# Causal linear attention in two 64x64 diagonal blocks, a compact running state, and one VectorE mask over four PSUM banks

## The chip, the cores and the metric

The kernel runs on all 8 cores of one Trainium2 chip, each with its own two sequences. The metric is the device time in microseconds of the slowest core; the kernel before was timed three times (267.37, 267.93, 267.74, median 267.74). Engines by the profile's names: PE is TensorE (PEld its weight loads), DVE is VectorE, ACT is ScalarE, POOL is GpSimd, SP issues most transfers.

## The reference, cut to what matters

```
x = x + layernorm(attention(layernorm(x)));  x = x + layernorm(ffn(layernorm(x)))
attention: q = elu(x Wq')+1, k = elu(x Wk')+1, v = x Wv', 16 heads of 16
  kv_cumsum = cumsum over tokens of k (x) v;  k_cumsum = cumsum of k
  out = (q . kv_cumsum) / max(q . k_cumsum, 1e-6);  out Wo'
ffn: h = gelu(x ternary(W_fc)'), layernorm with w and b, times ternary(W_proj)'
x is 16 x 1024 x 256; hidden width of the ffn 1024; all float32
```

The cumulative sum is what makes the attention causal. In tiles of tokens it is a sum of two parts: what the tokens of this tile give each other (scores k.q, masked by order, times v), and what all tiles ahead give (a state of k (x) v sums, times q).

## The kernel before, in words

Each core has 16 tiles T of 128 tokens, 8 in each of two sequences (`TILES`, `TPB`). Four tiles are a block (`TB`), for which keys, queries and values are made together, a piece in each tile's slot of the block ahead ("front" work: `project_kq`, `project_v`, `turn_k`, `turn_xn`, `denominators`). The program is written out by hand: each engine's function lists its work slot by slot in `one_batch`, in fixed order, with semaphores between engines. There is no scheduler. A slot holds three stages of three tiles at once: attention of tile T, the first layer norm's residual of T-1 (`turn_x1`, `split_x1T`), and the feed-forward part of T-2 (`hidden_half`, gelu, `turn_u`, `split_uT`, `project_out`).

Attention of one tile before the change. Heads stand in four groups of 32 partitions j, times two halves h of the 256 columns. `score_half` (L1263) makes for one h four products of 32 rows, 128 keys and 256 columns (two heads by 128 queries), one to each of the four banks `bank_s`; the two halves are apart in PE's order, with `hidden_half` between. Of the four groups, two are copied by ACT (`raw_half`, L391) and masked by POOL (L349), two are masked by DVE (`mask_half`, L806). Then PE adds the state times the queries (L1355, two products of 128x128) and the masked scores times the values (L1366, 16 products of 128 rows, 32 wide, 128 columns) in `bank_g0`; DVE multiplies by the reciprocal denominators (`oT`, L956), PE applies Wo (L1388), and last comes the tile's k (x) v (L1400, two 128x128 products), which DVE masks by head (L983) and POOL adds to the state (L365). A float32 product is two passes and so two records in the trace.

Other lines named below: L1172 `hidden_half`, L1201 `turn_u`, L1211 `project_out`, L1180 `turn_x1`, L1102 `turn_den`, L822 `centre_half`, L829 `split_uT`, L1006 the write of x1, L482 the gelu of ACT, L735 `multiply_qk`.

## Time and profile before

| | |
|---|---|
| median of three timed runs | 267.74 us (267.37 to 267.93) |
| profiled execution, time | 266.93 us |
| its span, slowest core (6) | 265.4 us |
| spans of the eight cores | 260.5 to 265.4 us |
| granted PE clock, core 6 | 0.956 of full over the span |
| busy: PE, DVE, ACT, POOL | 230.1, 196.8, 152.6, 125.6 us |

The cores differ by how long PE's clock is at half early in the span: on core 6 the granted clock is 0.57, 0.50, 0.78 and 0.50 in the four stretches of 6 us from 26 to 50 us, on core 0 (span 260.7 us) 0.78, 0.65, 1.00 and 1.00. "Busy" is the time in which at least one instruction of the engine ran, so products that run side by side count once. A slot is taken here from one tile's product with Wo (L1388) to the next tile's.

### The profile page before, as it was taken

What the parts mean: (1) busy time and instruction counts of PE and PEld (TensorE: products, weight loads), DVE (VectorE), ACT (ScalarE), POOL (GpSimd) and SP (SyncE); (2) the same over time, 40 slices, a digit from 0 to 9 for tenths busy, and PEclk for the clock granted to TensorE, in tenths of its full rate; (3) what the DMA queues carried; (4) which work ended last, traced back from release to release, by engine and by line L of the source; (5) the groups of instructions that cost most, each with busy time, mean ns of one, the idle gap of its engine ahead of it and who ended that gap; (6) DMA issues with size and microseconds to landing.
All of it is one profiled execution on the core that took longest, in us unless ns stands there. A gap on an engine that the chain in (4) does not pass through costs nothing.

```text
span 265.4 us, 6521 instructions; the slowest of 8 cores (260.5 to 265.4 us)
## 1 busy us (share of the span) xinstructions
PE 230.1 (87%) x1862; PEld 180.9 (68%) x1862; DVE 196.8 (74%) x462; ACT 152.6 (58%) x341; POOL 125.6 (47%) x243
## 2 busy tenths in 40 slices
PE   0797987899998989999989989999989889898780
PEld 0585864766877778687768686778676848677670
DVE  6759568565978875679898864679797786967684
ACT  2457542357558574696366657885584544645470
POOL 5122115054656545537494624355666382745224
PEclk9999557699999999999999999999999999999997
DMA  5993000000000000000000000000000000000001
GB/s 138 302 301 132 2 0 1 2 0 1 2 20 4 21 2 0 23 0 22 2 20 2 21 2 21 2 21 2 14 9 21 2 21 2 21 2 21 4 0 59
DMA packets 7186, 8.28 MB, mean 31 GB/s; under 512 B 624, under 2 KB 6768, under 8 KB 7152
## 3 DMA queue, kind: packets, MB, share of 16 engines
q1 hardware_dynamic: 6864, 7.61, 9.3%
q8 instruction: 16, 0.26, 0.4%
q10 hardware_dynamic: 288, 0.26, 0.3%
q14 instruction: 18, 0.15, 0.2%
HBM read 5.77 MB, written 2.10 MB: 30 GB/s over the span
## 4 chain that ended last, share of the span: by engine, by line
PE 54%; DVE 18%; issue 12%; POOL 6%; ACT 5%; DVEq 2%; ACTq 1%; POOLq 0%
PE ps L1211 9%; PE ps L1074 7%; PE ps L1172 6%; PE ps L1366 5%; PE ps L1263 5%; PE ps L1388 4%; DVE hid_u L822 3%; PE ps L1112 3%; PE ps L1201 3%; PE ps L1084 3%; PE ps L1355 2%; PE ps L1400 1%; ACT uT L391 1%; DVE y L850 1%; DVE x L1006 1%
## 5 line engine op out<-in xcount | busy, mean ns | idle before, releaser
L349 POOL TENSOR_SCALAR_AFFINE_SELECT probs<-raw 128x256 f32<-128x256 f32 x64 | 33.6, 552 | 29.1 <-ACT raw L391 28.5
L482 ACT ACTIVATE hid_u<-ps,x_rstd 128x512 f32<-128x512 f32 x30 | 20.6, 689 | 27.4 <-PE ps L1172 27.1
L326 POOL TENSOR_TENSOR ffn_rstd<-ffn_ve,minus_half 128x1 f32<-128x1 f32 x16 | 14.0, 874 | 38.4 <-DVE ffn_ve L835 38.4
L806 DVE TENSOR_TENSOR probs<-ps,causal 128x256 f32<-128x256 f32 x64 | 24.1, 414 | 10.6 <-PE ps L1263 10.3
L1263 PE MATMUL ps<-q_par,kT 32*128 32x256 f32 x256 | 30.0, 430 | 1.3 <-ACT raw L391 1.1
L1211 PE MATMUL ps<-w_projT,uT 128*128 128x256 f32 x208 | 27.7, 285 | 1.5 <-DVE uT L829 1.5
L1211 PEld LDWEIGHTS ps<-w_projT,uT 128*128 128x128 f32 x208 | 25.1, 188 | 4.3 <-issue 4.3
L308 POOL TENSOR_TENSOR ln_ve<-ln_mv,eps_col 128x1 f32<-128x1 f32 x40 | 14.2, 355 | 25.6 <-DVE ln_mv L687 24.2
L822 DVE SCALAR_TENSOR_TENSOR hid_u<-hid_u,hid_neg_mean,ln_w_rows 128x512 f32<-128x512 f32 x30 | 25.1, 876 | 1.5
L1263 PEld LDWEIGHTS ps<-q_par,kT 32*128 32x128 f32 x256 | 15.9, 186 | 14.0 <-issue 13.4
L1201 PE MATMUL ps<-ident,hid_u 128*128 128x128 f32 x120 | 18.1, 277 | 7.5 <-DVE hid_u L822 6.9
L1172 PE MATMUL ps<-w_fcT,x1T_hi 128*128 128x512 f32 x64 | 22.6, 434 | 1.2 <-DVE x1T_lo L841 1.2
L391 ACT ACTIVATE uT<-ps 128x512 fp32r<-128x512 f32 x30 | 17.4, 601 | 10.7 <-PE ps L1201 10.5
L829 DVE TENSOR_TENSOR uT<-ps,uT 128x512 fp32r<-128x512 f32 x30 | 19.7, 682 | 4.7 <-ACT uT L391 3.9
L391 ACT ACTIVATE raw<-ps 128x256 f32<-128x256 f32 x64 | 21.0, 383 | 2.4 <-PE ps L1263 2.4
L1201 PEld LDWEIGHTS ps<-ident,hid_u 128*128 128x128 f32 x120 | 13.0, 141 | 12.1 <-issue 11.8
L1172 PE MATMUL ps<-w_fcT,x1T_lo 128*128 128x512 f32 x64 | 20.0, 394 | 0.0
L1366 PE MATMUL ps<-probs,v_pad 128*32 128x128 f32 x512 | 19.0, 294 | 0.7 <-ACT kq_neg L406 0.7
L1388 PE MATMUL ps<-w_oT,oT 128*128 128x256 f32 x64 | 17.4, 397 | 1.3 <-DVE oT L956 1.3
L507 ACT ACTIVATE hid_sq<-hid_u,hid_neg_mean 128x1024 f32<-128x1024 f32 x15 | 17.5, 1170 | 0.0
L311 POOL TENSOR_TENSOR ln_rstd<-ln_ve,minus_half 128x1 f32<-128x1 f32 x24 | 15.0, 626 | 3.5 <-POOL ln_ve L308 0.2
L1366 PEld LDWEIGHTS ps<-probs,v_pad 128*32 128x32 f32 x512 | 14.2, 117 | 2.9 <-issue 1.1
(161 smaller groups left out, 530.7 us busy)
## 6 DMA issues: line engine op xcount, KB each, us to landing
out<-out_sb SPq DMA_DIRECT2D x16, 128.0 KB, 1.7
x_all<-x SPq DMA_DIRECT2D x3, 512.0 KB, 9.7
hid_u<-w_fc_t SPq DMA_DIRECT2D x1, 1024.0 KB, 10.7
v_pad<-w_proj_t SPq DMA_DIRECT2D x1, 1024.0 KB, 13.0
k_tok<-w_kqv_t SPq DMA_DIRECT2D x3, 256.0 KB, 6.0
ln_w_rows<-ln_w SPq DMA_DIRECT2D x1, 512.0 KB, 8.7
x_all<-x ACTq DMA_DIRECT2D x2, 128.0 KB, 2.8
x_all<-x SPq DMA_DIRECT2D x2, 128.0 KB, 2.6
```

The lines of the kernel that those rows point to most:

```text
L349: pl.affine_select(out=probs[:, j, h], in_=raw[:, i, 2 * h:2 * h + 2], compare_op=ALU.is_ge, fill=0.0, base=0, pattern=[[0, 2], [1, P]], c ...
L391: return sc.activation(dst, src, ACT.Copy)
L482: sc.activation(hid_of(n)[:, half * HALF_F:(half + 1) * HALF_F], ffn_bank(n)[half], ACT.Gelu, scale=x1_rstd[:, n % 4:n % 4 + 1], accum_out ...
L806: ve_.tensor_tensor(probs[:, j, h], bank_s[j][:, 2 * h * P:2 * (h + 1) * P].rearrange("p (e t) -> p e t", t=P), causal[:].unsqueeze(1).to_ ...
L822: ve_.scalar_tensor_tensor(u_of(n)[:, cols], hid_of(n)[:, cols], hid_neg_mean[:, n % 2:n % 2 + 1], ln_w_rows[:, cols], ALU.add, ALU.mult). ...
L829: ve_.tensor_tensor(uT_of(n, 1)[:, cols], ffn_bank(n)[half], uT_of(n, 0)[:, cols], ALU.subtract).then_inc(uT_lo_ready, 1)
L1172: op = te.matmul(ffn_bank(tiles - 1)[n], part[:, a], w_fcT[:, a, n * HALF_F:(n + 1) * HALF_F], start=i == 0, stop=i == 3)
L1201: op = te.transpose(ffn_bank(n)[half][:, c * P:(c + 1) * P], u_of(n)[:, f * P:(f + 1) * P], ident[:])
L1211: op = te.matmul(y_bank(n)[:, 0:D], uT_of(n, i)[:, c * P:(c + 1) * P], w_projT[:, c], start=i == 0 and c == 0, stop=i == 1 and c == FC - 1)
L1263: op = te.matmul(bank_s[j][:, 2 * h * P:2 * (h + 1) * P], kT[rows, b, h, cols], q_par[rows, h, r].rearrange("p e t -> p (e t)"), start=Tru ...
L1366: op = te.matmul(bank_g0[rows, h * P:(h + 1) * P], v_pad[:, b, r, h * HH + 2 * j + e], probs[:, j, h, e], start=t == 0 and h == 0 and e == ...
L1388: op = te.matmul(wo_bank(T0 + t)[:, 0:D], oT[:, a], w_oT[:, a], start=a == 0, stop=a == KH - 1)
```

## The change

Each tile of 128 tokens is cut in two halves s of 64 (`SUB`). Scores are made only within a half: 16 products of 32 rows, 64 keys and 128 columns, in one run, and all 1024 remaining elements of a partition are masked by a single DVE instruction over four banks (`mask`); ACT's copies and POOL's selects are gone. What the first half gives to the second now goes through the state: the state is kept twice, `state[:, 0]` ahead of the tile and `state[:, 1]` ahead of its second half, and in compact form, 32 columns for a pair of heads. PE's state part becomes 16 products of 32x32x64, the values part 32 products of 64 rows, 32 wide, 64 columns, and k (x) v 16 products of 64 rows, 32 wide, 32 columns, taken for the second half of this tile and the first half of the next. The outputs of the two halves stand in two banks (`num_out` in the first two score banks, `kv_out` in the other two).

With it the slots are written in another order: `project_out` of a tile is moved one slot later (T-3 in the slot of T), the two `hidden_half` stand together behind the scores, `turn_u` stands behind the values part, the write of x1 is moved to the next slot's head on DVE, and the last slots are unrolled otherwise.

```diff
-        raw = sb("raw", [P, 2, 2 * KH, P])
-        probs = sb("probs", [P, PAIRS, KH, 2, P])
-        state = sb("state", [P, KH, P])
+        probs = sb("probs", [P, PAIRS, KH, 2, SUB])
+        state = sb("state", [P, 2, KH, 2 * HD])
+        num_out = ps[:, 0:2, 0:KH * SUB]
+        kv_out = ps[:, 2:4, 0:KH * 2 * HD]
...
@@ pool: one_batch
-                            pl.affine_select(out=probs[:, j, h], in_=raw[:, i, 2 * h:2 * h + 2],
-                        pl.tensor_tensor(state[:], state[:], state_add[:], ALU.add).then_inc(state_ready, 1)
+                        pl.tensor_tensor(state[:, 0], state[:, 1], state_add[:, 1], ALU.add).then_inc(state_mid, 1)
+                        reached(pool, state_mid, batch * (TPB - 1) + t + 1)
+                        pl.tensor_tensor(state[:, 1], state[:, 0], state_add[:, 0], ALU.add).then_inc(state_ready, 1)
+                    inv_std("ln2", T + 1)
@@ dve
+            def mask(T):
+                reached(dve, scores_done, T + 1)
...
+                ve_.tensor_tensor(probs[:].rearrange("p j h e t -> p j (h e) t"),
+                                  ps[:, 0:PAIRS, 0:D].rearrange("p j (g t) -> p j g t", t=SUB),
+                                  causal_sub[:].unsqueeze(1).unsqueeze(1).to_broadcast([P, PAIRS, 2 * KH, SUB]),
+                                  ALU.mult).then_inc(masked, 1)
@@ pe: scores
+                        for s in range(2):
+                            cols = slice(r * P + s * SUB, r * P + (s + 1) * SUB)
+                            op = te.matmul(bank_s[j][s * SUB:(s + 1) * SUB, h * P:(h + 1) * P], kT[rows, b, h, cols],
+                                           q_par[rows, h, r, s].rearrange("p e t -> p (e t)"),
+                                           start=True, stop=True, skip_group_check=True)
+                op.then_inc(scores_done, 1)
+
+            def from_state(b, r, t):
+                for s in range(2) if t else (1,):
+                    cols = slice(r * P + s * SUB, r * P + (s + 1) * SUB)
+                    for h in range(KH):
+                        for j in range(PAIRS):
+                            rows = slice(j * 2 * HD, (j + 1) * 2 * HD)
+                            te.matmul(num_out[rows, s, h * SUB:(h + 1) * SUB], state[rows, s, h], qT[rows, b, h, cols],
+                                      start=h == 0, stop=False, skip_group_check=True)
+
+            def numerators(b, r, t):
+                for h in range(KH):
+                    for e in range(2):
+                        for j in range(PAIRS):
+                            for s in range(2):
+                                toks = slice(s * SUB, (s + 1) * SUB)
+                                op = te.matmul(num_out[j * 2 * HD:(j + 1) * 2 * HD, s, h * SUB:(h + 1) * SUB],
+                                               v_pad[toks, b, r, h * HH + 2 * j + e], probs[toks, j, h, e],
...
+            def keys_values(parts, out=kv_out):
+                for h in range(KH):
+                    for j in range(PAIRS):
+                        for s, b, r in parts:
...
+                            op = te.matmul(out[j * 2 * HD:(j + 1) * 2 * HD, s, h * 2 * HD:(h + 1) * 2 * HD],
+                                           k_tok[toks, b, r, h * P + j * 2 * HD:h * P + (j + 1) * 2 * HD], vals,
```

PE's order in the slot of tile 13, a slot with no front work, from the queries' state part to the product with Wo. Before (`state` times `qT`, then the masked scores `probs` times the values):

```order
L1180 MATMUL ps<-ident,x1 128x128 [waits x1_ready]
L1180 MATMUL ps<-ident,x1 128x128
L1102 MATMUL ps<-ident,den_wide 128x128 [waits den_wide_ready]
L1102 MATMUL ps<-ident,den_wide 128x128
L1201 MATMUL ps<-ident,hid_u 128x128 [waits u_ready]
L1201 MATMUL ps<-ident,hid_u 128x128 x3
L1201 MATMUL ps<-ident,hid_u 128x128 [waits u_ready]
L1201 MATMUL ps<-ident,hid_u 128x128 x3
L1355 MATMUL ps<-qT,state 128x128 [waits state_ready]
L1355 MATMUL ps<-qT,state 128x128
L1366 MATMUL ps<-probs,v_pad 32x128 [waits dve_masked,pool_masked]
L1366 MATMUL ps<-probs,v_pad 32x128 x15
```

Now, the same place:

```order
L1166 MATMUL ps<-ident,x 128x128 [waits x1_ready]
L1166 MATMUL ps<-ident,x 128x128
L1088 MATMUL ps<-ident,den_wide 128x128 [waits den_wide_ready]
L1088 MATMUL ps<-ident,den_wide 128x128
L1251 MATMUL ps<-qT,state 32x64 [waits y_read,state_ready,masked]
L1251 MATMUL ps<-qT,state 32x64 x15
L1261 MATMUL ps<-probs,v_pad 32x64 x32
L1276 MATMUL ps<-v_pad,k_tok 32x32 x16
L1187 MATMUL ps<-ident,hid_u 128x128 [waits u_ready]
L1187 MATMUL ps<-ident,hid_u 128x128 x3
L1187 MATMUL ps<-ident,hid_u 128x128 [waits u_ready]
L1187 MATMUL ps<-ident,hid_u 128x128 x3
```

18 products have become 64, the four transposes of each `u` half moved behind them, and the wait for the mask and the wait for y (`y_read`, DVE's reading of the projection's output) stand ahead of the state part. DVE's order at the turn from one such slot to the next, before (from the variance of the feed-forward part, `ffn_ve`, to the write of x1, named `x`):

```order
L835 TENSOR_SCALAR ffn_ve<-hid_sq_sum 128x1 [waits hid_var_ready]
L850 SCALAR_TENSOR_TENSOR y<-ps,ffn_rstd,bias_rows 128x256 [waits y_done,ffn_rstd_ready]
L684 BN_STATS fin_stats<-y 128x6 [waits y_read]
L687 BN_AGGR fin_mv<-fin_stats 128x2 [waits fin_ve_ready]
L983 TENSOR_TENSOR state_add<-ps,headblock 128x256 [waits kv_done]
L684 BN_STATS ln_stats<-ps 128x6 [waits wo_done]
L687 BN_AGGR ln_mv<-ln_stats 128x2 [waits ln2_ve_ready]
L692 TENSOR_SCALAR y_n<-y,fin_mv,fin_rstd 128x256 [waits out_ready,fin_rstd_ready]
L806 TENSOR_TENSOR probs<-ps,causal 128x256 [waits scores_done] x2
L1006 SCALAR_TENSOR_TENSOR x<-ps,ln_rstd,x_all 128x256 [waits ln2_rstd_ready,out_ready]
```

Now:

```order
L826 TENSOR_SCALAR ffn_ve<-hid_sq_sum 128x1 [waits hid_var_ready]
L661 BN_STATS ln_stats<-ps 128x6 [waits wo_done]
L664 BN_AGGR ln_mv<-ln_stats 128x2 [waits ln2_ve_ready]
L785 TENSOR_TENSOR probs<-ps,causal_sub 128x1024 [waits scores_done]
L910 SCALAR_TENSOR_TENSOR x<-ps,ln_rstd,x_all 128x256 [waits ln2_rstd_ready,out_ready]
L661 BN_STATS ln_stats<-x 128x6 [waits x1_ready]
L664 BN_AGGR ln_mv<-ln_stats 128x2 [waits ln3_ve_ready]
L841 SCALAR_TENSOR_TENSOR y<-ps,ffn_rstd,bias_rows 128x256 [waits y_done,ffn_rstd_ready]
L661 BN_STATS fin_stats<-y 128x6 [waits y_read]
L664 BN_AGGR fin_mv<-fin_stats 128x2 [waits fin_ve_ready]
L805 TENSOR_SCALAR hid_neg_mean<-hid_sum 128x1 [waits gelu_done]
```

The projection's y, an older tile's, is scaled behind the write of x1 instead of ahead of the second norm's moments (`ln_mv`, taken from the product with Wo), and the whole mask, 1024 elements in one instruction, stands between these moments and the write of x1, where one half's two mask instructions stood.

## Rows read from the trace of the kernel before

**Rows 1.** The page, busy time of each engine.
```profile
PE 230.1 (87%) x1862; PEld 180.9 (68%) x1862; DVE 196.8 (74%) x462; ACT 152.6 (58%) x341; POOL 125.6 (47%) x243
```
**Rows 2.** Busy by stretch, one slot each; columns in the first line.
```profile
core 6: us, PE busy (x) PEld busy (x) DVE busy (x) ACT busy (x) POOL busy (x), PEclk, DMA share, GB/s
85.20:100.40 15.20, 14.41 (x128) 11.69 (x127) 11.54 (x30) 9.86 (x23) 8.29 (x16) 1.00 0.03 10
...
171.50:185.30 13.80, 13.38 (x123) 10.86 (x123) 11.71 (x25) 10.20 (x23) 6.66 (x13) 1.00 0.04 11
...
197.80:211.00 13.20, 12.20 (x115) 9.76 (x114) 9.78 (x25) 7.60 (x18) 7.29 (x14) 1.00 0.04 12
211.00:222.60 11.60, 10.28 (x99) 7.85 (x98) 8.92 (x22) 5.53 (x14) 6.43 (x13) 1.00 0.04 13
...
233.90:244.30 10.40, 9.48 (x91) 7.05 (x90) 8.76 (x21) 5.54 (x14) 5.91 (x12) 1.00 0.04 13
244.30:265.40 21.10, 12.27 (x80) 10.45 (x78) 13.19 (x32) 7.84 (x17) 6.84 (x15) 0.93 0.06 20
sum 193.60, PE 174.31 PEld 137.78 DVE 147.61 ACT 115.76 POOL 101.44; mean PE 12.45 PEld 9.84 DVE 10.54 ACT 8.27 POOL 7.25
```
**Rows 3.** Groups by line, shapes apart: busy us, mean ns of one, idle before.
```profile
L349 POOL TENSOR_SCALAR_AFFINE_SELECT probs<-raw 128x256 f32<-128x256 f32 x64 | 33.6, 552 | 29.1 <-ACT raw L391 28.5 <-issue 0.2
L1263 PE MATMUL ps<-q_par,kT 32*128 32x256 f32 x256 | 30.0, 430 | 1.3 <-ACT raw L391 1.1 <-DVE kT L898 0.3
...
L806 DVE TENSOR_TENSOR probs<-ps,causal 128x256 f32<-128x256 f32 x64 | 24.1, 414 | 10.6 <-PE ps L1263 10.3
...
L391 ACT ACTIVATE raw<-ps 128x256 f32<-128x256 f32 x64 | 21.0, 383 | 2.4 <-PE ps L1263 2.4
...
L365 POOL TENSOR_TENSOR state<-state,state_add 128x256 f32<-128x256 f32 x12 | 9.5, 791 | 0.0
...
L735 DVE TENSOR_TENSOR qk_sum<-qT,k_sum 128x1024 f32<-128x1024 f32 x4 | 4.9, 1216 | 0.3 <-DVE k_sum L726 0.2
```
**Rows 4.** Timeline of the slot of tile 13: start, length, engine and line.
```profile
212.77 0.63 PE L1172 MATMUL ps<-w_fcT,x1T_lo 128*128 128x512 f32 x2
213.33 0.71 PE L1263 MATMUL ps<-q_par,kT 32*128 32x256 f32 x8
...
213.97 0.74 PE L1172 MATMUL ps<-w_fcT,x1T_hi 128*128 128x512 f32 x2
...
215.11 1.01 PE L1263 MATMUL ps<-q_par,kT 32*128 32x256 f32 x8
...
215.28 0.69 ACT L482 ACTIVATE hid_u<-ps,x_rstd 128x512 f32<-128x512 f32 x1 [0.24 <-PE ps L1172]
...
216.06 0.44 PE L1180 MATMUL ps<-ident,x 128*128 128x128 f32 x2
...
216.81 1.71 DVE L822 SCALAR_TENSOR_TENSOR hid_u<-hid_u,hid_neg_mean,ln_w_rows 128x512 f32<-128x512 f32 x2
...
217.85 0.63 PE L1201 MATMUL ps<-ident,hid_u 128*128 128x128 f32 x4 [1.14 <-DVE hid_u L822]
...
219.12 0.61 PE L1355 MATMUL ps<-qT,state 128*128 128x128 f32 x4
...
219.66 1.08 PE L1366 MATMUL ps<-probs,v_pad 128*32 128x128 f32 x32
...
220.67 2.08 PE L1211 MATMUL ps<-w_projT,uT 128*128 128x256 f32 x16
...
222.60 1.02 PE L1388 MATMUL ps<-w_oT,oT 128*128 128x256 f32 x4
...
223.46 0.61 PE L1400 MATMUL ps<-v_pad,k_tok 128*128 128x128 f32 x4
...
223.82 0.48 PE L1172 MATMUL ps<-w_fcT,x1T_hi 128*128 128x512 f32 x1
```
**Rows 5.** Timeline cut to the first, then to the first four score records.
```profile
177.59 0.48 PE L1263 MATMUL ps<-q_par,kT 32*128 32x256 f32 x1
...
177.59 0.50 PE L1263 MATMUL ps<-q_par,kT 32*128 32x256 f32 x4
```
**Rows 6.** The line of the values part: durations min, median, max in ns.
```profile
L1366 PE MATMUL ps<-probs,v_pad x512: 269/273/423, 30.9 to 243.0; 128*32 128x128 f32 x171
```

More of the change, by code:

```diff
@@ L226, in run_batches, with slots @@
             one_batch(BATCHES - 1, False, True)
-        def slots(batch, first, last):
+        def slots(batch):
             for t in range(TPB):
-                yield t, t >= 1 or not first, t >= 2 or not first
+                yield t, batch * TPB + t
         def has_front(t, last):
@@ new lines, in one_batch @@
+            def one_batch(batch, first, last):
+                for t, T in slots(batch):
+                    g, b, r = block_tile(T)
+                    front, early = has_front(t, last), first and t < TB
+                    nblk, nb = g + 1, (g + 1) % BPB
+                    after_front = T > 0 and has_front((T - 1) % TPB, last and t > 0)
+                    if T and not after_front:
+                        mask(T)
+                    if T:
+                        write_x1(T - 1)
+                    if early and r == 2:
+                        capped_k(nblk, nb)
+                    elif front and r == 2:
+                        add_k(nblk, nb)
+                    elif front and r == 3:
+                        sum_k(1, nblk, nb)
+                    if T >= 3:
+                        scale_y(T - 3)
+                    if after_front:
+                        mask(T)
+                    if T >= 2:
+                        hid_mean(T - 2)
+                        for half in range(2):
+                            centre_half(half, T - 2)
+                    if T >= 3:
+                        normalise_y(T - 3)
@@ L961, in one_batch @@
                         above_cut(1, 0, proj_nat, proj_flat)
-                    if last and t == TPB - 1:
-                        split_x1T(T0 + t - 1)
+                    if T >= 2:
+                        for half in range(2):
+                            split_uT(half, T - 2)
                     if not last:
@@ L987, in one_batch @@
[L987 to L995 removed]
+                    reached(dve, wo_done, T + 1)
@@ L1370, in one_batch @@
[L1370 to L1381 removed]
+                    numerators(b, r, t)
```

550 lines of the change are left out of this document (237 added, 313 removed).

## The prediction

> **What bounds the kernel now.** I read the busy shares first: PE is busy 87% of the span, DVE 74% [rows 1]. That is an average, so the next view is busy time slot by slot [rows 2]. From 71.8 us on PE is busy 174.3 of 193.6 us; in a slot with front work, 14.4 of 15.2 or 13.4 of 13.8, in the plain slots of tiles 13 and 15, 10.3 of 11.6 and 9.5 of 10.4. DVE has 11.5 of 15.2, 11.7 of 13.8, 8.9 of 11.6. Only the tail, 21.1 us with 12.3 of PE and 13.2 of DVE, is a chain of waits. So PE's own work sets the length of a slot, and DVE is the next engine, near it where the keys of a block are summed (171.5 to 185.3 us). ACT and POOL lie well below. POOL waits 28.5 us for ACT's copies [rows 3], but POOL's 33.6 us of selects and ACT's 21.0 us of copies lie beside PE, and taking them away is worth nothing by itself. The question is what PE's attention work costs when it is 80 small products a tile instead of 28, and what the new order leaves PE waiting for.
>
> **PE, per tile.** Prices come from the slot of tile 13 [rows 4]. Wo's product is four passes of 256 columns and takes 222.60 to 223.46, 0.215 us a pass: 0.107 us for 128 columns, 0.054 for 64, 0.027 for 32. Four products in four row groups start (0.50 - 0.48) / 3 = 7 ns apart [rows 5], so side by side costs almost nothing. What one pass of 64 columns costs is not shown, nor products divided by rows and by columns at once.
> - Scores: each half takes 0.64 us to the next group (213.33 to 213.97), and entering it costs 0.1 (the pair ahead takes 0.56 us, 212.77 to 213.33, where two products of 512 columns are worth 0.48 by the projection's 16 of 256 in 1.93). Two halves: 1.5 us. Now one run, in which each h has eight array tiles (four j, two s): 2 h x 2 passes x 0.107 = 0.43, with fill and one entry 0.65. Saved 0.85. If only four run side by side, eight passes, 0.86 + 0.22: saved 0.4.
> - Values: 32 records in four column groups, 219.66 to 220.67, 1.01 us, of which eight passes of 0.107 are 0.86. Now 64 records, eight side by side, eight passes of 0.054 = 0.43, with the entry 0.55. Saved 0.45; nothing, if the two row halves take turns.
> - State part: 219.12 to 219.66, 0.54. Now 32 records on four diagonal array tiles, eight passes of 0.054 plus an entry: 0.55. Nothing saved. If the four took turns it would be 32 x 0.054 = 1.7, 1.2 us lost.
> - Keys by values: 223.46 to 223.82, 0.36. Now 32 records, at least 32 x 7 ns = 0.22. Saved 0.15; it follows the values in the same shape, without an entry.
> Sum: 1.45 us less a tile; the bounds run from -0.8 (the state part in turns, the values unchanged, scores by four) to 1.45. I take the upper end, since the only rows with small tiles show them side by side.
>
> **DVE, ACT, POOL, per tile.** DVE had four masks of 414 ns with starts overlapping, 24.1 us in 16 tiles, 1.5 a tile; one instruction of 1024 elements has 1.2 us in L735's row [rows 3]. Saved 0.3. Reading k (x) v covers 128 instead of 256 elements: 0.1 to 0.15 saved. DVE is thus 0.4 lighter, 10.1 on average where it had 10.5 [rows 2], while PE falls from 12.45 to 11.0. The distance between the two halves, and DVE's order begins to matter. POOL trades one state add of 0.79 us for two of a quarter of the width: 0.35 to 0.8 us for the pair, beside others' work.
>
> **What is late next.** The plain slot closes on itself. From Wo of T-1: scores 0.65, `project_out` 2.0 (220.67 to 222.60), the hidden halves 0.95 each (twice the pair's 0.48): the second ends at 4.6 us. Then gelu, 0.69 and its accumulator's 0.19, to 5.7; the mean, 0.2; two centrings, 1.71, to 7.9. PE spends the time on x1, denominators, state, values and keys (2.1 us, to 6.7), then waits a little for each half of `u`. Before, PE's wait there was 1.14 us [rows 4]; it is 0.3 to 0.5 now, but behind the centrings DVE still has y_n, x1T_lo and oT, three of 0.41 us, ahead of Wo, so that Wo starts at 9.2 and ends at 10.1. PE's work in it is 10.3 - 1.45 = 8.9. I take 10.1 where there were 11.6, so 1.3 of 1.45 arrives. In slots with front work the projection pieces cover gelu, and the ring opens elsewhere: DVE waits at the head of the slot for ln_rstd of POOL, which now also has ffn_rstd and both state adds ahead of it, with no mask to fill the time (it stands behind scale_y there), 1 to 1.5 us; the front piece then waits for y_read, and the values for the late mask. Of 1.45 I let half arrive, 0.65 a slot, with 0 and 1.45 as the ends.
>
> **The sum,** against the span of 265.4 [rows 2].
> - Start to 85.2: tiles 1 to 3 gain 0.8 each, the constants and the longer first mask ahead of `multiply_qk` cost 0.4: 83.1.
> - 85.2 to 197.8, eight slots with front work: 112.6 - 8 x 0.65 = 107.4.
> - 197.8 to 233.9, three slots: 36.1 to 32.1 (the first has 13.2 with its denominators, and gains 1.4).
> - Tile 15: 10.4 to 10.1; half of `project_out` and tile 14's hidden part were pulled forward or back there already.
> - Tail: a whole `project_out` of 2.0 instead of half now stands behind the last Wo, ahead of `turn_x1`. It lies under the chain of moments, POOL and x1 for 3.2 us; 0.7 sticks out: 21.8.
> Together 254.5. The execution lay 1.5 us above its span (266.9), the median 0.8 above that, so 254.5 + 2.3 = 256.8, say 257.
>
> **A rule that speaks against it.** The row of the state part says nothing of four row groups that write into one bank: the scores before had a bank each. The sum above goes by their running side by side. The Trainium skill, TensorEngine Tiling (Array Packing), section Restrictions and Gotchas, says that row tiles cannot access one PSUM bank at the same time. By it the state part is in turns, and this is rival B.
> The first four score records start 7 ns apart [rows 5]. The Trainium skill, TensorE: Matmul & The Clock Gate, section Part 1, gives about 25 ns as the least distance of two matmuls however few columns they have; the trace disagrees for different array tiles, and no run here shows it for 64 records in a row. By it, 160 records at 25 ns are an estimate of 4.0 us a tile and a time of about 277, by the 7 ns the sum stays; rival C prices the same from rows.
>
> **Rivals.**
> - A, all of PE's gain arrives. PE idles 0.4 to 1.3 us a slot now [rows 2] and would go on so: 16 x 1.45 = 23, less the tail's 0.7: 245. For it: PE's share of 0.9 and more. Against: the order of DVE above. 0.15.
> - B, row groups take turns (in one bank, or rows with columns): the state part loses 1.2, the rest keeps 1.45, 0.25 a tile is left, 4 us, and the new order's ring matters less: 263. 0.2. Its near kin, DVE's ring giving back all in the front slots, gives 107.4 + 5.2 = 112.6 there: 262, another 0.1.
> - C, the number of products is the price, slower. 160 records a tile (5 x 32) instead of 56. If a small record cannot start faster than the values' records do in a row today, (1.08 - 0.27) / 31 = 26 ns [rows 4, 6], the four groups cost 160 x 0.026 = 4.2 us against 1.5 + 1.01 + 0.54 + 0.36 = 3.4 now: 0.75 more a tile on the engine that bounds, and the tail's 0.7, 267.7 + 15 x 0.75 + 0.7 = 280. It decides from 3.4 / 160 = 21 ns a record. For it: no long row of records is faster in this trace. Against: 26 ns is just the price of their columns (0.107 / 4), and the first four start 7 ns apart [rows 5]. 0.15.
> - The clock: PE was at half speed for much of 26 to 50 us, and less PE work early may lengthen that. Some us either way, in the range.
>
> **How the numbers follow.** The forecast has 0.4 (own range 252 to 261), A 0.15, B and kin 0.3, C 0.15. The range leaves out most of C and part of A: 246 to 272. A measurement of this kernel can tell 0.2% (0.5 us) from no change. Faster: forecast, A and nearly all of B: 0.81; same 0.03; slower 0.16.
>
> **What would show it.** Right: the values part near 0.5 us and the state part near 0.55; scores in one run under 0.8; PE's busy time near 207 us; plain slots near 10.1 us and the wait of turn_u under 0.5. Wrong: records of the small products 20 ns apart or more; a state part over 1 us (B); plain slots of 10 but front slots of 14 (DVE); PE's clock at half beyond 60 us; a tail over 23 us.

## The result, and the profile after

The changed kernel takes 260.9 us (median of 4 runs, 259.54 to 261.55), the kernel before on the same chip 267.56 (267.24 to 267.93): ratio 0.9734, 95% interval 0.9684 to 0.9784. It is 6.7 us faster; the forecast was 257.0, and 260.9 is inside its range, but the 6.7 us do not come from where the forecast put them. (Some executions of any kernel here have one die at a lower clock or are slower as a whole; every ratio leaves these out, so in two experiments, e4 and e13, the median lies above what its ratio says.)

The page of the slowest core (5), busy time, granted clock and instruction fetches:

```profile
span 258.7 us, 9369 instructions; the slowest of 8 cores (253.4 to 258.7 us)
...
PE 212.3 (82%) x3478; PEld 177.5 (69%) x3478; DVE 188.4 (73%) x419; ACT 134.0 (52%) x277; POOL 91.2 (35%) x195
...
PEclk9999756999997799999979999999975999999996
...
q8 instruction: 29, 0.48, 0.7%
```

PE is busy 212.3 us where it was 230.1 [rows 1], and its share fell from 87% to 82%: it now waits more than before. The clock line is new. Before, it read

```profile
PEclk9999557699999999999999999999999999999997
```

so PE was at full speed from the ninth slice (some 53 us) to the last, in the tail. After the change it falls again in three places in the middle. Of the stretches of [rows 2], one slot each from Wo to Wo, here are those of tiles 4, 6, 7 and 12 to 15, and the tail, on core 5, with the columns of [rows 2]:

```profile
76.40:93.60 17.20, 16.14 (x231) 13.92 (x231) 12.00 (x28) 9.44 (x21) 5.64 (x12) 0.80 0.03 10
...
106.30:120.50 14.20, 11.73 (x227) 10.32 (x226) 11.29 (x24) 10.22 (x20) 5.62 (x12) 1.00 0.06 20
120.50:134.70 14.20, 10.91 (x194) 9.22 (x193) 11.00 (x24) 5.79 (x13) 6.47 (x12) 0.89 0.02 5
...
189.90:206.90 17.00, 14.08 (x219) 12.11 (x217) 9.98 (x23) 8.58 (x18) 4.89 (x10) 0.80 0.02 6
206.90:216.60 9.70, 8.95 (x200) 7.24 (x201) 7.97 (x21) 4.24 (x10) 4.06 (x10) 1.00 0.06 18
216.60:227.00 10.40, 8.81 (x201) 7.47 (x202) 8.17 (x20) 3.59 (x10) 4.05 (x10) 1.00 0.04 14
227.00:237.00 10.00, 8.70 (x171) 6.89 (x169) 7.98 (x19) 5.14 (x12) 4.43 (x10) 1.00 0.05 17
237.00:258.70 21.70, 13.50 (x86) 11.53 (x86) 14.28 (x34) 8.04 (x18) 7.21 (x15) 0.91 0.07 25
```

Against [rows 2], with the forecast beside it:

| stretch | before (core 6) | after (core 5) | change | forecast |
|---|---|---|---|---|
| start to Wo of tile 3 | 85.2 | 76.4 | -8.8 | -2.1 |
| tiles 4 to 11 | 112.6 | 113.5 | +0.9 | -5.2 |
| tiles 12 to 14 | 36.1 | 37.1 | +1.0 | -4.0 |
| tile 15 | 10.4 | 10.0 | -0.4 | -0.3 |
| tail | 21.1 | 21.7 | +0.6 | +0.7 |
| span | 265.4 | 258.7 | -6.7 | -10.9 |

Up to Wo of tile 3 more was won than forecast, and from there on nothing on these two cores. Core 6 of before had a slow start, so the means over the eight cores of each execution are the fairer comparison: 82.6 to 76.6 up to Wo of tile 3, 112.6 to 111.8 in tiles 4 to 11, 36.1 to 36.1 in tiles 12 to 14. Where the eleven slots lose it stands in PE's waits, the engine's own view of them (us in all, times, longest):

```profile
PE ps L1378 <- DVE oT L962: 6.3, 6, 1.8
PE ps L1098 <- DVE qk_sum L712: 4.2, 2, 2.2
PE ps L1251 <- DVE probs L785: 3.9, 5, 1.2
PE ps L1080 <- DVE y L841: 3.5, 2, 2.0
PE ps L1276 <- issue: 3.4, 2, 1.8
```

and in the timeline of the slot of tile 11 and the head of tile 12's (from 189.9), PE first, then DVE over the same time:

```profile
184.32 0.63 PE L1080 MATMUL ps<-ident,kT 128*128 128x128 f32 x4 [1.51 <-DVE y L841]
186.08 0.91 PE L1251 MATMUL ps<-qT,state 32*32 32x64 f32 x32 [1.13 <-DVE probs L785]
...
192.92 3.35 PE L1098 MATMUL ps<-headblock,qk_sum 128*128 128x8 f32 x16 [1.96 <-DVE qk_sum L712]
...
180.87 0.48 DVE L910 SCALAR_TENSOR_TENSOR x<-ps,ln_rstd,x_all 128x256 f32<-128x256 f32 x1 [1.50 <-POOL ln_rstd L313]
...
182.27 1.28 DVE L703 TENSOR_TENSOR_SCAN k_sum<-ones,k_sum,kT 128x512 f32<-128x512 f32 x1
183.47 0.46 DVE L841 SCALAR_TENSOR_TENSOR y<-ps,ffn_rstd,bias_rows 128x256 f32<-128x256 f32 x1
...
184.71 1.23 DVE L785 TENSOR_TENSOR probs<-ps,causal_sub 128x1024 f32<-128x1024 f32 x1
...
191.56 1.22 DVE L712 TENSOR_TENSOR qk_sum<-qT,k_sum 128x1024 f32<-128x1024 f32 x1
```

DVE waits 1.50 us for POOL, then takes a sum of k ahead of y and of the mask; PE, whose next products need both, stands idle three times. The 16 denominator products then take 3.35 us at half clock; in a slot at full clock the same 16 take 1.85 (e9, below). The last of the five waits has no releaser at all. It is two stops, one of 1.79 us in the slot of tile 6 and one of 1.57 in that of tile 14, each in the middle of a run of equal products. The second:

```profile
223.21 0.81 PE L1261 MATMUL ps<-probs,v_pad 64*32 64x64 f32 x61
...
223.86 0.45 PE L1276 MATMUL ps<-v_pad,k_tok 64*32 64x32 f32 x28
225.89 0.21 PE L1276 MATMUL ps<-v_pad,k_tok 64*32 64x32 f32 x1 [1.57 <-issue]
```

### The profile page after: what moved, and what is told of

Its sections match the earlier page's. It is cut to its first block, busy times and chain, and to the rows that moved or that the text cites. A ratio compares the mean times of both kernels' runs of the same rounds, so it can differ in the third digit from the quotient of the medians.

```text
span 258.7 us, 9369 instructions; the slowest of 8 cores (253.4 to 258.7 us)
## 1 busy us (share of the span) xinstructions
PE 212.3 (82%) x3478; PEld 177.5 (69%) x3478; DVE 188.4 (73%) x419; ACT 134.0 (52%) x277; POOL 91.2 (35%) x195
## 4 chain that ended last, share of the span: by engine, by line
PE 45%; DVE 16%; issue 15%; ACT 10%; POOL 6%; DVEq 3%; DMA 3%; ACTq 1%; SPq 1%; POOLq 0%
PE ps L1060 8%; PE ps L1198 7%; PE ps L1158 5%; PE ps L1098 4%; PE ps L1187 4%; PE ps L1261 3%; PE ps L1378 3%; DMA k_tok<-w_kqv_t 3%; PE ps L1238 2%; PE ps L1251 2%; ACT uT L382 2%; DVE uT L820 2%; DVEq L662 2%; POOL ffn_rstd L328 2%; ACT hid_u L463 2%
## 5 line engine op out<-in xcount | busy, mean ns | idle before, releaser
L1198 PE MATMUL ps<-w_projT,uT 128*128 128x256 f32 x240 | 35.4, 302 | 0.6 <-ACT uT L382 0.6
L1198 PEld LDWEIGHTS ps<-w_projT,uT 128*128 128x128 f32 x240 | 32.7, 207 | 1.6 <-issue 1.3
L488 ACT ACTIVATE hid_sq<-hid_u,hid_neg_mean 128x1024 f32<-128x1024 f32 x15 | 17.2, 1149 | 11.9 <-DVE hid_neg_mean L805 11.9
L334 POOL TENSOR_TENSOR out_sb<-y_n,x 128x256 f32<-128x256 f32 x15 | 10.9, 728 | 33.2 <-DVE y_n L669 31.1
L813 DVE SCALAR_TENSOR_TENSOR hid_u<-hid_u,hid_neg_mean,ln_w_rows 128x512 f32<-128x512 f32 x30 | 21.3, 748 | 1.7 <-DVE hid_neg_mean L805 0.2
L785 DVE TENSOR_TENSOR probs<-ps,causal_sub 128x1024 f32<-128x1024 f32 x16 | 19.6, 1223 | 2.4 <-PE ps L1238 2.4
L382 ACT ACTIVATE uT<-ps 128x512 fp32r<-128x512 f32 x30 | 16.9, 600 | 6.7 <-PE ps L1187 6.3
L1378 PEld LDWEIGHTS ps<-w_oT,oT 128*128 128x128 f32 x64 | 11.7, 202 | 9.4 <-issue 8.3
L910 DVE SCALAR_TENSOR_TENSOR x<-ps,ln_rstd,x_all 128x256 f32<-128x256 f32 x16 | 7.7, 483 | 12.7 <-POOL ln_rstd L313 12.7
L1187 PEld LDWEIGHTS ps<-ident,hid_u 128*128 128x128 f32 x120 | 14.2, 151 | 2.9 <-issue 2.3
L1261 PE MATMUL ps<-probs,v_pad 64*32 64x64 f32 x1024 | 14.7, 240 | 0.0
L1251 PE MATMUL ps<-qT,state 32*32 32x64 f32 x480 | 10.4, 223 | 4.4 <-DVE probs L785 3.9
L1158 PEld LDWEIGHTS ps<-w_fcT,x1T_lo 128*128 128x128 f32 x64 | 12.0, 188 | 2.8
```

The source lines that it names most:

```text
L382: return sc.activation(dst, src, ACT.Copy)
L785: ve_.tensor_tensor(probs[:].rearrange("p j h e t -> p j (h e) t"), ps[:, 0:PAIRS, 0:D].rearrange("p j (g t) -> p j g t", t=SUB), causal_s ...
L813: ve_.scalar_tensor_tensor(u_of(n)[:, cols], hid_of(n)[:, cols], hid_neg_mean[:, n % 2:n % 2 + 1], ln_w_rows[:, cols], ALU.add, ALU.mult). ...
L1158: op = te.matmul(ffn_bank(n)[half], part[:, a], w_fcT[:, a, half * HALF_F:(half + 1) * HALF_F], start=i == 0, stop=i == 3)
L1187: op = te.transpose(ffn_bank(n)[half][:, c * P:(c + 1) * P], u_of(n)[:, f * P:(f + 1) * P], ident[:])
L1198: op = te.matmul(y_out(n), uT_of(n, i)[:, c * P:(c + 1) * P], w_projT[:, c], start=i == 0 and c == 0, stop=i == 1 and c == FC - 1)
```

## The experiments

All times are ratios to the kernel before on the same chip, in the same session, since its median moves by 0.2 us between sessions. The changed kernel stands at 0.9734.

**e1: fill PE's idle time at the turns.** A clock question: eight products on zero data behind Wo.

```diff
+                    if front and r == 3:
+                        keep_clock(8, bank_s[1])
```

> The changed kernel, with eight products of zeros (128 x 512, bfloat16) added on PE behind Wo in the three slots that end a block (tiles 3, 7, 11), where PE waits 0.9 to 2.0 us for DVE's xn or qk_sum. Theory 1 (the clock): the stretches at half clock that begin near 81, 131 and 186 to 193 us follow from PE standing still at the turn of a block, and cost 2 to 3.5 us each; with the gap filled the stretch at the turn is at full clock, the denominators take 1.7 instead of 3.3 us and project_out 2.0 instead of 3.8, and the kernel takes 255 to 258 us. Rival (the gaps ahead, 1.5 us for y_read and 1.1 us for the mask in the same slots, bring the clock down by themselves): the half-clock stretches stay and the time is 260 to 262.

257.98 us (256.68 to 259.07), ratio 0.9657, 0.9596 to 0.9717. More work on PE, and 2 us less, though the two intervals overlap a little. The clock line shows the first dip of the middle gone and the two later ones left:

```profile
PEclk9999558999999999999979999999759999999998
```

The slot of tile 4 takes 15.1 at 1.00 where it took 17.2 at 0.80. This holds beyond one core: 15.1 at 1.00 on all eight, where the changed kernel's eight took 14.8 to 17.2, six of them below full clock. So in this slot the clock costs time, and filling PE's idle time keeps it up. At the other two turns half clock stays on most cores (the rival); two of the eight have none left in the middle, where every core of the changed kernel had some.

**e2: q times k_sum earlier on DVE** (ahead of the split of uT, in the slots of tiles 3, 7 and 11).

```diff
+                    if front and r == 3:
+                        multiply_qk(nblk, nb)
                     if T >= 2:
                         for half in range(2):
                             split_uT(half, T - 2)
```

> The changed kernel, with DVE's qk_sum (1.22 us) moved ahead of the two splits of uT in the slots of tiles 3, 7 and 11. Theory 1 (DVE's order makes PE wait at the turn): the wait of L1098 for qk_sum in tile 11's slot falls from 2.0 to about 0.7 us, the clock stays up there more often, and the time falls to 257 to 260. Rival (what is late is only exchanged): project_out of the next slot waits for uT_lo instead, 1.2 us later, and the time stays at 260 to 262.

258.51 (257.43 to 259.28), ratio 0.9675, 0.9625 to 0.9726. It helps where it was aimed, and hurts elsewhere:

```profile
75.90:95.20 19.30, 17.55 (x231) 15.45 (x231) 11.85 (x28) 9.63 (x21) 4.80 (x12) 0.73 0.03 9
...
191.50:203.10 11.60, 10.52 (x218) 9.12 (x216) 8.94 (x22) 8.31 (x17) 4.05 (x10) 1.00 0.03 7
```

Tile 12's slot falls from 17.0 to 11.6 (11.6 to 11.9 on the eight cores, where it was 14.0 to 17.0). Tile 4's takes 19.3 at 0.73 on this core, 15.2 to 19.3 on the eight: there the transposes of the next xn stand behind Wo, and they now wait for DVE 1.75 us where it was 0.89, since the moved product is ahead of xn.

**e3: keys by values behind the transposes of u.** It breaks the run of 64 small products, 128 records (state, values, keys), in two, moved in PE's order alone.

```diff
                     if T >= 2:
                         turn_u(0, T - 2)
                         turn_u(1, T - 2)
+                        keys_now()
```

> The changed kernel, with the keys-by-values products (L1276, 32 records) moved behind the transposes of u, so that the run of 128 small records is cut in 96 and 32. Theory 2 (instructions): PE's three stops of 1.6 to 1.8 us without a releaser (117.5, 174.5 and 224.3 us on core 5, each with an instruction packet of 16 KB under way) come because 64 float32 products in a row use up a packet of instructions faster than the next one lands; with the run cut at least two of the three are gone or under 0.5 us, and the products fill the wait for oT: 254 to 258. Rival (the stops belong to PSUM or the engine's shape change): they stay where they are, only the 0.2 to 0.4 us a slot of oT's wait is filled: 258 to 260.

260.24 (260.21 to 261.39), ratio 0.9757, 0.9707 to 0.9808: no difference from the changed kernel that can be told, so theory 2's 254 to 258 missed. On the slowest core the stop in tile 14's slot is gone (9.8 where it was 10.4; 0.51 us is left on six of the others), but one of 1.04 us appeared in that of tile 11, and the slots of tiles 6 and 10 take 14.0 each where they took 14.2 and 14.0. Stops without a releaser depend on what is issued around them; shortening them by moving these products was worth nothing that can be measured.

**e4: the scaling of y and the mask ahead of the sums of k on DVE.**

```diff
+                    if T >= 3:
+                        scale_y(T - 3)
+                    if after_front:
+                        mask(T)
...
                     elif front and r == 3:
                         sum_k(1, nblk, nb)
-                    if T >= 3:
-                        scale_y(T - 3)
-                    if after_front:
-                        mask(T)
```

> The changed kernel, with DVE's sum of k (1.27 us, slots of tiles 3, 7, 11) and the k it is made of (1.23 us, slots of tiles 2, 6, 10) moved behind the mask. Theory 3 (the order at the head of DVE's slot is what PE waits for): the wait of 1.5 us for y_read in the block's last slot goes, the wait of 1.1 us for the mask stays near 1 us (1.3 us earlier mask, 1.5 us earlier PE), six slots gain about 1 us each less what comes back in the centrings: 256 to 259, lower still if the clock then stays up. Rival: the centring of u is 1.25 us later and PE waits for it instead, time 260 to 262.

262.99 (258.58 to 267.43, 6 runs), ratio 0.9711, 0.966 to 0.9763. In the profiled run the slot of tile 11 takes 12.6 where it was 13.6, and PE's wait for y falls from 3.5 us to 0.4 (and that for the mask from 3.9 to 1.6):

```profile
PE ps L1080 <- DVE y L841: 0.4, 1, 0.4
```

The clock still falls (tile 12 takes 15.0 at 0.89, for the wait for `qk_sum` stays), and by the ratios 0.6 us are gained, which can't be told from none. The place aimed at did gain: tiles 4 to 11 take 109.9 us in the mean over the cores, where it was 111.8.

**e6 and e7: what is a microsecond of PE worth?** The product of state and queries left out of the kernel before (e6) and of the changed kernel (e7); the output then lacks what earlier tiles contribute.

```diff
-                        for h in range(KH):
-                            te.matmul(bank_g0[:, h * P:(h + 1) * P], state[:, h], qT[:, b, h, cols],
-                                      start=h == 0, stop=False, skip_group_check=True)
```

> The kernel before, with the product of the state and the queries left out of the values of every tile (the output then lacks what earlier tiles contribute). It takes 0.54 us of PE a tile out, 16 x 0.54 = 8.6 us, and touches no other engine and no order. It asks what a microsecond taken from PE is worth in the kernel before, where PE has 12.45 of some 13.7 us a slot. Theory A (PE bounds that kernel, and the gaps that make the clock fall come only when much more is taken away): at least 3/4 arrives, 6.5 to 8.6 us, 259 to 261, with no stretch at half clock after 60 us. Rival B (PE is already at the edge there; taking any work away opens waits for DVE and lets the clock fall): half or less arrives, 263 to 266, with half clock after 60 us in the rows.

265.11 us (264.64 to 266.5), ratio 0.9925, 0.9899 to 0.9951. The expectation counted 16 tiles; the first of each batch has no such product (PE's records fall by 56, 14 times 4), so 14 x 0.54 = 7.6 us were taken out. 2.0 us arrive (1.3 to 2.7), about a quarter. The slots of tiles 4, 5, 6 and 13, to be read against 15.2, 15.2, 13.6 and 11.6 of before:

```profile
84.10:99.20 15.10, 13.99 (x125) 11.38 (x123) 11.68 (x30) 10.15 (x23) 8.43 (x16) 1.00 0.03 10
99.20:114.00 14.80, 14.22 (x113) 10.91 (x112) 9.61 (x25) 9.39 (x21) 7.19 (x16) 1.00 0.03 11
114.00:128.00 14.00, 12.94 (x118) 10.24 (x117) 12.10 (x28) 10.47 (x23) 7.99 (x16) 1.00 0.04 12
...
209.40:220.80 11.40, 9.91 (x95) 7.40 (x93) 8.92 (x22) 5.53 (x14) 6.39 (x14) 1.00 0.04 14
```

PE has 0.3 to 0.6 us less to do in each, and the slots take from 0.4 less to 0.4 more. Over the eight cores, tiles 4 to 11 give back 0.3 us of 3.8 (tile 8 has no such product), tiles 12 to 14 give back 0.6 of 1.6. Rival B holds on the time and fails on the clock, which stays at 1.00: PE was at the edge already, and not because of the clock. A share of 0.89 (tile 13, [rows 2]) to 0.98 (tile 5, 14.83 of 15.2 us) did not mean that PE set the slots. This is one piece of PE's work taken out at one place; what the same time is worth at another place, at the scores for one, was not run.

> The changed kernel with the same product left out (the output lacks what earlier tiles contribute): 32 small products and 0.58 us of PE a tile, 9.3 us in all. Theory A (in the changed kernel the slots with front work are set by DVE's order, by the clock and by stops for instructions, so PE's work there is no longer the price): 2 to 5 us arrive, 256 to 259, mostly in the plain slots and at the three stops without a releaser, which should shrink since 128 instructions fewer are drawn in the dense stretch. Rival B (PE still bounds as before): 7 to 9 us arrive, 252 to 254. Set against the run of before with the same product left out it gives the two exchange rates.

257.41 (255.82 to 257.97), ratio 0.9629, 0.9592 to 0.9665: some 2.8 us (1.1 to 4.5) below the changed kernel, for 15 x 0.58 = 8.7 us of PE. Theory A on the time. The rest became a longer wait for oT, 12.3 us in 15 waits where it was 6.3 in 6,

```profile
PE ps L1377 <- DVE oT L962: 12.3, 15, 2.0
```

and none of the eight cores has a stop above 0.5 us without a releaser left: with 16 products (32 records) fewer in the run they are gone. Half clock is still there, in tiles 4, 8 and 12.

**e8: the same kernel, shifted in memory.**

```diff
-            pe.wait_ge(idle_ready, 1)
+            for _ in range(56):
+                pe.wait_ge(idle_ready, 1)
```

> The changed kernel with 55 further waits, all long satisfied, at the very start of PE's stream, where PE waits for the first loads anyway: nothing else is changed, but every later instruction of PE stands 55 places further on in memory. Theory A (the three stops of 1.6 to 1.8 us without a releaser, in the slots of tiles 6, 10 and 14, come from the fetching of instructions in packets of 16 KB, and where a packet's end falls decides where PE stops): the stops come at other products, earlier by about 55 instructions of PE, or in other slots, and one or two may vanish or shrink; the time changes by -4 to +2 us with them. Rival B (a wait that the profile doesn't name, such as a bank or a semaphore): the stops stay at the same products with the same length, and the time is within 0.3% of the changed kernel's 260.9.

262.95 (262.41 to 263.7), ratio 0.9855, 0.9818 to 0.9893: 55 instructions that do nothing cost 1.2%, 3 us. The stop in tile 14's slot is gone (9.7 where it was 10.4), those without a releaser are now in the slots of tiles 7 and 11, each inside a row of equal products:

```profile
132.95 0.66 PE L1188 MATMUL ps<-ident,hid_u 128*128 128x128 f32 x4 [0.91 <-issue]
...
190.67 0.43 PE L1277 MATMUL ps<-v_pad,k_tok 64*32 64x32 f32 x20 [1.85 <-issue]
```

Nearly only the place of the instructions in memory differs, and the stops moved: theory A, with a price beyond its range. The other cores agree. In the changed kernel all eight have the stop in tile 14's slot and six that in tile 6's; here none has one above 0.8 us in either, and six have one in tile 7's. In tiles 7 and 11 they fall beside PE's other waits, and the slots behind them take 17.3 us at 0.80 and 17.1 at 0.70.

The traces hold more on these stops than the experiments used. Queue 8 brings instructions in packets of 16 KB, one every 9 us or so. In the 4 us from 222 on core 5 of the changed kernel, cut in 40 slices, it is the only transfer, and begins in the fifteenth:

```profile
GB/s 0 0 0 0 0 0 0 0 0 0 0 0 0 0 164 0 0 0 0 0 0 0 0 0 0 0 0 0 0 0 0 0 0 0 0 0 0 0 0 0
```

It runs from 223.49 to 224.39 us, and PE stops from 224.31 to 225.89. It is so everywhere: of the 150 stops above 0.5 us without a releaser behind 40 us, on all cores of the changed kernel and of the experiments, every one ends 1.2 to 1.6 us after such a packet has ended. The kernel before and e6, with 16 packets each, and e7, with 25, have no such stop.

**e9: three mends together** (e4; e2 in tile 11's slot alone; four zero products instead of eight).

```diff
+                    if front and r == 3 and not turns_ahead(t, last):
+                        multiply_qk(nblk, nb)
...
+                    if front and r == 3:
+                        keep_clock(4, bank_s[1])
```

> The changed kernel with three mends together, and nothing left out of the computation: DVE masks the scores ahead of the sums of k in the first slots of a block's end (as in e4), the product q x k_sum is moved ahead of the split of uT only in the slot of tile 11, whose Wo is followed by no turning of xn (as in e2, there alone), and four products on zero data stand behind Wo in the slots of tiles 3, 7 and 11 (half of e1's). Theory A (gaps of PE at the turns of a block, and the half clock that follows them, are most of what the changed kernel fails to win): the gains of e1 (2.9 us), e2 (2.4) and e4 (up to 2) overlap but largely add: 255 to 257, half-clock time after 60 us down to 0 to 10 us a core. Rival B (the clock falls somewhere else as soon as one place is mended, or the gaps only move): 258 to 260, no better than e1 alone.

253.67 (251.3 to 254.89, 6 runs), ratio 0.9483, 0.9442 to 0.9524: 6.7 us below the changed kernel by the ratios, more than theory A gave. The single gains add to less (2.1, 1.6 and 0.6), but each of them is uncertain by some 2 us, and e9 holds only a part of e1 and e2, so more than a sum is not shown. Tiles 11, 12 and 14:

```profile
176.90:189.80 12.90, 11.29 (x209) 9.89 (x210) 10.52 (x23) 4.54 (x11) 4.90 (x10) 0.87 0.01 1
189.80:202.30 12.50, 11.54 (x222) 9.49 (x221) 9.59 (x23) 8.61 (x18) 4.05 (x10) 1.00 0.05 14
...
212.10:221.80 9.70, 9.07 (x201) 7.30 (x201) 7.99 (x21) 4.31 (x11) 4.05 (x10) 1.00 0.04 15
```

Tiles 12 to 14 together take 32.0 where the changed kernel has 37.1 (the forecast said 32.1). Its denominators at full clock, in tile 12's slot:

```profile
191.51 1.85 PE L1100 MATMUL ps<-headblock,qk_sum 128*128 128x8 f32 x16
```

What is left is 2 us ahead of Wo in the slots of tiles 6 and 10, where DVE sums the first half of k ahead of oT:

```profile
121.88 1.10 PE L1380 MATMUL ps<-w_oT,oT 128*128 128x256 f32 x4 [1.97 <-DVE oT L962]
...
119.95 1.47 DVE L703 TENSOR_TENSOR_SCAN k_sum<-ones,kT 128x512 f32<-128x512 f32 x1
```

**e11, e12 and e13: that sum at the head of the next slot,** in the changed kernel (e11), in e9 (e12), and in e9 without zero products (e13).

```diff
+                    if front and r == 3:
+                        sum_k(0, nblk, nb)
                     if T:
                         write_x1(T - 1)
```

> The changed kernel with one DVE instruction moved: the running sum of the first half of k (1.47 us), which stands ahead of oT in the slots of tiles 2, 6 and 10, goes to the head of the next slot, where DVE otherwise waits 1.2 us and more for POOL's ln_rstd. Theory A (PE's idle 1.6 to 2.0 us ahead of Wo in the slots of tiles 6 and 10 is a wait for DVE, which computes this sum before oT; a stop for instructions there only lies beside it): the idle falls to 0.6 us or less in each, the slots of tiles 6 and 10 shorten by 1.2 us each, and the clock no longer falls right behind them; the next slots lose up to 0.4 each at DVE. 3 to 4 us in all, 257 to 258. Rival B (the stop is PE's own, for instructions): the idle stays at 1.6 us or more at the same place, under other names, and the time is 260 to 261.

263.58 (263.31 to 263.9), ratio 0.9858, 0.9832 to 0.9885: slower than the changed kernel, against both theories. Each is right in one slot. Tile 10 falls from 14.0 to 12.6 us (A); in tile 6 the wait for oT only gave way to a stop without a releaser (B):

```profile
119.51 0.31 PE L1276 MATMUL ps<-v_pad,k_tok 64*32 64x32 f32 x18 [2.34 <-issue]
```

It did so on seven of the eight cores. And what neither counted: at the head of the next slot the sum delays y, PE's waits for y rise from 3.5 to 5.7 us, and the slots of tiles 7 and 11 take some 15 where they took 14.

> The run of the three mends (e9, 253.7) with the same sum moved to the head of the next slot as well; nothing is left out of the computation. Theory A (DVE's order is what the changed kernel's slots with front work wait for, and each wait removed also spares a stretch of half clock): another 2.5 to 4 us, 250 to 251, slots 4 to 11 from 109.4 to some 106, and no half clock but at one place or none. Rival B (those slots are by now set by PE's own work or by the head of the slot): 253 to 254.

255.39 (254.34 to 255.87), ratio 0.9542, 0.9515 to 0.957: worse than e9 by 1.6 us, where theory A had 250 to 251 and rival B 253 to 254. Tiles 7, 10 and 11 on core 0, the fastest of this execution (tile 6 as tile 10, 12.6):

```profile
116.60:130.50 13.90, 10.28 (x192) 8.11 (x193) 12.29 (x26) 5.40 (x14) 6.47 (x12) 1.00 0.04 12
...
158.00:170.50 12.50, 11.59 (x226) 10.07 (x225) 9.16 (x20) 10.41 (x21) 4.05 (x10) 1.00 0.04 13
170.50:185.30 14.80, 11.64 (x208) 9.70 (x209) 12.66 (x24) 5.40 (x13) 5.87 (x10) 0.81 0.05 17
```

The two aimed at give 1.4 us each against e9; the two behind them take 1.0 and 1.9 more. On the eight cores tile 12's slot, partly at half clock, takes 13.0 to 14.6, where it is 12.5 on seven of e9's.

> The same as e12, without the products on zero data behind Wo in the slots of tiles 3, 7 and 11. Theory A (the clock falls because of PE's idle times, and with the long ones gone at their root there is nothing left for the fillers to do): within 1 us of e12, and as little half clock. Rival B (the shorter waits of 0.6 and 0.7 us around Wo still let it fall): half clock comes back behind the slots of tiles 3, 7 and 11, 3.4 to 6.8 us each, and the time is 2 to 3 us above e12.

256.87 (255.39 to 260.36), ratio 0.9561, 0.9525 to 0.9596. The median is 1.5 us above e12's, but by the ratios it is 0.5 us, with an uncertainty of 1.2: theory A's "within 1 us" on the time, and rival B's 2 to 3 us are not there. So no gain of the zero products can be told here.

**e15: the sum behind the moments of Wo's product,** into DVE's wait for POOL, with q's product behind them as well; and POOL computes ln_rstd ahead of its two state additions.

```diff
+                    reached(dve, wo_done, T + 1)
+                    moments("ln2", bank_g1[:, 0:D], T + 1)
...
                     elif front and r == 2:
                         add_q(nblk, nb)
...
+                    if front and r == 2:
+                        sum_k(0, nblk, nb)
...
+                    inv_std("ln2", T + 1)
                     if t < TPB - 1:
```

> The run of the three mends (e9, 253.7) with two further moves, nothing left out of the computation. In the slots of tiles 2, 6 and 10 DVE takes the moments behind Wo first, and only then the product for q and the running sum of k's first half, into the time in which it waits 1.2 to 1.5 us for POOL's ln_rstd; and POOL computes that ln_rstd ahead of the two state additions instead of behind them. Theory A (e11 and e12 were right that PE waits ahead of Wo in the slots of tiles 6 and 10 for this sum, 1.4 us each, and lost it again because at the head of the next slot the sum held up y_read and the mask by 1.3 us): the slots of tiles 6 and 10 take 12.7 as in e12, those of tiles 7 and 11 stay at 12.8 to 13.3 instead of 13.9 and 15.8, and DVE's wait for ln_rstd falls from 12.7 us to some 8: 249.5 to 251.5. Rival B (shorter slots of tiles 6 and 10 bring PE to the next dense run of small products with fewer instructions fetched, and it stops there as in e12, 1.8 us with half clock behind it, whatever DVE does): the slot of tile 11 takes 15 or more again, and the time is 253 to 255.

252.5 (250.86 to 254.24, 6 runs), ratio 0.9439, 0.9396 to 0.9481: the best of all medians, 1.2 us below e9, though the intervals overlap. It lies between the two forecasts. Tiles 6 and 10 take 12.6, tile 7 13.3, and DVE's wait for ln_rstd is 5.7 us (A). Tile 11 still takes 14.0, with a stop of 1.53 us in the same run of products and half clock behind it (B's step, at half its price):

```profile
172.50:186.50 14.00, 10.60 (x208) 8.96 (x209) 12.53 (x24) 5.33 (x12) 5.75 (x10) 0.93 0.05 18
...
184.65 0.21 PE L1278 MATMUL ps<-v_pad,k_tok 64*32 64x32 f32 x1 [1.53 <-issue]
```

## Why the prediction came out as it did

The direction and the size were forecast from "PE's own work sets the length of a slot". e6 shows that this step was wrong for the one piece of work it took out: in the kernel before, a microsecond less of PE was worth 0.26 us at the end, and under 0.1 in the slots with front work. What went right went right by other steps, and the nearness of the number is luck.

- **PE's prices.** From tile 9's slot, which is at full clock and where PE waits for nothing: scores 0.63 us (forecast 0.65), state part 0.57 (0.55), values 0.60 (0.55), keys by values 0.45 (0.22):

```profile
155.26 0.69 PE L1238 MATMUL ps<-q_par,kT 32*64 32x128 f32 x32
155.89 0.73 PE L1158 MATMUL ps<-w_fcT,x1T_hi 128*128 128x512 f32 x2
...
159.78 0.65 PE L1251 MATMUL ps<-qT,state 32*32 32x64 f32 x32
160.35 0.81 PE L1261 MATMUL ps<-probs,v_pad 64*32 64x64 f32 x61
160.95 0.21 PE L1276 MATMUL ps<-v_pad,k_tok 64*32 64x32 f32 x2
...
161.40 1.09 PE L1187 MATMUL ps<-ident,hid_u 128*128 128x128 f32 x8
```

  Each is the distance from its start to the next group's. Together 2.25 instead of 1.97, so 1.16 us a tile are saved, not 1.45. (In the plain slots of tiles 12 and 13 the keys take 0.59 and 0.65, but PE is idle for 0.13 of it, ahead of the transposes.) The term mis-sized is the keys: 7 ns a record was a start distance of four records [rows 5], and a run of 32 has 14 ns. Scores and state part were near, so row groups in turns (rival B's mechanism) and 26 ns a record (rival C) both fall: 160 records take 2.25 us, 14 ns each, below C's turning point of 21. The Trainium skill's rule that row tiles cannot access one bank at the same time (TensorEngine Tiling (Array Packing), Restrictions and Gotchas) is not borne out by this row: 32 records in 0.57 us are what the forecast had for four side by side. The least distance of 25 ns that the Trainium skill gives in TensorE: Matmul & The Clock Gate, Part 1, would make an estimated 4.0 us of the 160; the measurement decides.
- **The start, -8.8 instead of -2.1.** Two terms were missing. `project_out` of tile 0 moved out of tile 2's slot: PE has 15.29 busy us there instead of 18.84, and the slot takes 17.5 instead of 20.2. The forecast had counted that product where it arrives, in the tail, and not where it left. And tile 1's slot took 16.9 on the profiled core of before and 12.6 after, both at a granted clock of 0.63. Where the early half clock falls in it is a part of this: it took 13.3 to 17.8 on the eight cores of before and 11.3 to 13.7 on those of after. Some 2 us are left between the best of each, where the forecast had 0.8; PE's wait of 1.54 us for ACT (`kq_pos`, ahead of the state part) is gone, one of 1.33 us for x1 is new, and what else adds to it was not looked into by a run.
- **Slots with front work, +0.9 instead of -5.2.** The forecast of 107.4 came near only with other orders: e9's cores have 108.3 to 110.1 there, e15's 106.9 to 109.0, the changed kernel's 109.7 to 113.9. The three causes named (ln_rstd at the head, y_read, the late mask) are those of the trace: over the whole kernel DVE's wait for ln_rstd rose from 2.6 to 12.7 us, PE's for y and mask are 7.4. What failed is their price. The text priced a wait at its length; the trace adds half clock behind it, 2.5 us in tile 4's slot alone (17.2 against 14.7 on seven of e9's cores). Missing too was DVE's sum of k ahead of oT, 1.4 us in each of the slots of tiles 6 and 10 once PE is faster.
- **Tiles 12 to 14, +1.0 instead of -4.0.** The plain slot of tile 13 gave more than forecast, 9.7 instead of 10.1, from 11.6: 1.9 us where PE's products saved 1.16. The new order must have given the rest; the two were not run apart. But tile 12's took 17.0: PE waited 1.96 us for `qk_sum`, behind waits for y and mask in the slot of tile 11, and ran at half clock. With these mended it takes 12.5. And tile 14's has a stop of 1.57 us without a releaser.
- **Tile 15 and the tail** came as forecast, 10.0 and 21.7 (10.1 and 21.8). DVE's mask took 1.22 us as priced.
- **The clock** stood among the rivals as "some us either way" and only for the early part, and "PE's clock at half beyond 60 us" among what would prove the prediction wrong. That is what happened. e1 shows that it costs: in tile 4's slot zero products keep the clock up, and 2.1 us go where it had fallen. PE is busy 212.3 us where 207 was forecast.
- **The count of products** does have a price, though not rival C's. What e1 to e15 support is this account: shorter PE work and DVE's new order opened waits; waits let the clock fall; a denser stream of instructions (9369 where there were 6521, packets of q8 29 where there were 16) brought stops of up to 2.3 us, which end behind the landing of an instruction packet. e8 moves these stops by placement, e7 removes them by fewer products.

So 257 stood near 260.9 by luck, because two errors partly cancelled: 6.7 us more at the start, of which 2.6 are the slow start of the one core that the sum was set against, and 10.9 less behind it. What e9 and e15 add is that the second part was there to be had: their 253.7 and 252.5 lie below the forecast.

Open: no run changed the fetching of instructions alone, so that PE waits for its instructions in these stops rests on e7, e8 and the times of the packets. Nor was an order found that keeps all the work and has no such stop on the slowest core. And how much of 6.7 us each of e9's three mends earns beside the others was not run; alone, in the mean over the cores, e4 takes 1.9 us from tiles 4 to 11, and from tiles 12 to 14 e2 takes 4.0 and e1 1.9; e9 takes 2.5 from the first stretch and 3.7 from the second.

## What to carry to other kernels

Before pricing a saving on an engine by its duration, take a piece of the same engine's work out of the kernel before and time it: here, at busy shares of about 0.9 and more, only a quarter came back. When an engine gets faster, list what the next engine does ahead of each value that it waits for, above all at the turns of a block, and move what nobody needs soon (a running sum, a state addition) behind it, into a wait; moved to the head of the next slot (e11, e12) it cost more than it gave. A wait of PE is to be priced with the clock behind it, and a change that shortens PE's work with few idle times may pay only once these are closed.

## What was not expected of the hardware

- PE's granted clock fell in mid-kernel from one level (2.4 GHz) to the other (1.2) where the kernel before kept it high from 53 us to the tail, with PE busy 82% against 87%. Zero products of 0.2 us each between real ones kept it up in one slot (tile 4's: 15.1 us at 1.00 on all eight cores with eight of them, 14.8 to 17.2 at 0.80 to 1.00 without).
- 55 instructions without effect cost 1.2% (0.9855 against 0.9734), with PE's stops without a releaser now beside its other waits. Every such stop above 0.5 us, 150 in all, ends 1.2 to 1.6 us after a packet of instructions has ended.
- Small products on different array tiles, four row groups writing to one bank, run side by side: 14 ns a record over the 160 records of a tile, 18 ns in the state part's run of 32.
